# A schedule constant of a fused graph and attention kernel: MLP steps take six edge groups instead of five

## The chip, the cores and the metric

The kernel runs on one core of one Trainium2 chip. The metric is the device time of one execution in microseconds. The kernel before was timed three times: 1627.57, 1635.68 and 1631.78 us, median 1631.78. The profiled execution is the one of 1627.57 us.

## The reference

```python
xn = layernorm(x)                                   # x: 6250 x 512, float32
h = relu(xn @ W1 + b1) @ W2 + b2                    # W1: 512 x 256
gnn = h + segment_sum(h[dst], src)                  # 100,000 edges
mix = performer_attention(xn) + MLP                 # layer norm, 512 -> 512 gelu 512 -> 512
x = x + gnn + mix
out = x + haar_ffn(layernorm(x))                    # small feed-forward net on the low-pass half
```

Two things matter here. The edge sum adds, for each of 100,000 edges, one row of 256 hidden values to the row of its source node. The kernel does it on the 256 values of `relu(xn @ W1 + b1)`, before W2. The dense stages (attention, MLP, the last feed-forward part) go over the 6250 rows in 25 steps of 250 rows (two tiles of 125).

## The kernel before

**Stages.** Phase 1 (to about 430 us) computes keys and hidden rows, stores the hidden rows to DRAM (`hidden_rows`) and sorts the edges by node tile. Phase 2 (25 steps) computes the attention output. The MLP stage (25 steps, the loop `for a in range(STEPS)`) takes layer norm, the first product (`features`), GELU and the second product (`mlp2`). A short join closes it. The tail (25 steps, the loop `for b in range(STEPS)`) multiplies the edge sums by W2, closes x, normalises it and runs the last feed-forward part (`fc1`, `fc2`).

**Edge groups.** The sorted edges are cut into 440 groups (`PAIRS`), numbered n = 0 to 439, of up to 256 edges each, two halves of 128. What one group costs on the engines:

- GpSimd gathers its rows from `hidden_rows`: two indirect DMAs per unit (line 720). Two groups share a unit for n < 50; from there each group has its own, unit n - 25. There are 415 units, 830 gathers.
- ScalarE makes the one-hot matrices, a batch for four groups at a time: eight rows (line 1431) and one closing instruction (line 1435).
- TensorE multiplies the one-hots with the gathered rows: four matmuls (lines 986, 987, 987, 989), results alternately in two banks (`bank`, `turn_bank`).
- VectorE adds the result to the sums of the node tile (line 1934).

The gathered rows lie in a ring of 12 units (`RING`). A gather may start only when the group of 12 units before has been multiplied (the wait on `g_mm`, line 718).

**Where the groups run.** All engines execute fixed, hand-written orders. The groups are spread over the stages as filler between the dense products by the constants of line 108: `SECOND` groups in each step of phase 2, `MLP[a]` in step a of the MLP stage, `JOIN` = 6 in the join, and what is left over (`LAST`, line 112) over the first 21 steps of the tail. In a step they are spread over four places (`spread(count, 4)`). Five groups give 1, 1, 1, 2 and six give 1, 2, 1, 2. In an MLP step the places are behind the first `features` half, between the two `mlp2` halves, behind the second `mlp2` half, and behind the second `features` half. In a tail step they are behind the opening of the x1 sums, between `fc1` and `fc2`, between `fc2` and the x1 products, and at the end. Two groups give 0, 1, 0, 1, three 0, 1, 1, 1 and four 1, 1, 1, 1.

**GpSimd's queue.** From the second phase on GpSimd issues gathers and, for the tail, one small inverse root per step (`roots`, line 729), all in one order:

```python
            for a in range(STEPS):
                gathers(units_before(BEFORE_MLP + sum(MLP[:a])) + RING)
            gathers(units_before(BEFORE_LAST - spread(JOIN, 3)[2]) + RING)
            roots(steps[0])
            roots(steps[1])
            for b in range(1, STEPS - 1):
                gathers(units_before(BEFORE_LAST + sum(LAST[:b])) + RING)
                roots(steps[b + 1])
            gathers(UNITS)
```

`roots(steps[b + 1])` waits for the variance that VectorE takes of x1 (`x1_rows`, line 2174 is its last instruction) and is waited for by ScalarE's `scaled_half` (line 1515). In a tail step ScalarE runs `copy_llT`, `copy_accT`, `scaled_half` of the next step and `tail_gelus` (line 1509) in that order, and TensorE's `fc2` (line 1235) waits for `tail_gelus`. The x1 products are lines 1167 to 1169.

In the MLP stage VectorE's `skip_rows` (lines 2128 and 2130) adds two matrices in SBUF, 1024 values per partition.

Of the kernel before, what the change touches and what calls it, by code (L numbers as in the profile page):

```python
# [12 lines left out]
STEPS = NT // 2  # L13
# [91 lines left out]
    return [count * (i + 1) // parts - count * i // parts for i in range(parts)]  # L105


TURN, SECOND, BETWEEN, MLP, JOIN, TAIL_TURN = (6, 14, 16), [14, 10, 9, 8] + [7] * (STEPS - 4), 4, [10] + [5] * (STEPS - 1), 6, 2
BEFORE_SECOND = [sum(TURN) + sum(SECOND[:u]) for u in range(STEPS + 1)]
BEFORE_MLP = BEFORE_SECOND[STEPS] + BETWEEN  # L110
BEFORE_LAST = BEFORE_MLP + sum(MLP) + JOIN
# [2196 lines left out]
```

How the kernel before makes its waits and increments, by code:

```python
        @block.sync  # L466
# [27 lines left out]
                sp.dma_start(t[:, :], d["c_" + s]).then_inc(c_in, 16)  # L494
            for t, s in ((fb2_bc, d["L0_ffn_fc2_b"].partition_broadcast(128)), (n2g, col(d["L0_mix_n2_g"])),
                         (n2b, col(d["L0_mix_n2_b"])), (m1b, col(d["L0_mix_mlp_b1"])), (f1b, col(d["L0_ffn_fc1_b"]))):
                sp.dma_start(t[:], s, allow_slow_non_contiguous=True).then_inc(rows_in, 16)
            table_v = rows(table)
            def store_r(t):
                sp.wait_ge(r_low, t.u + 2)
                move_rows(table_v[:, t.u * 2:t.u * 2 + 2, :], parted[t.b], r_st[t.b])
            for t in each_step(1):
                sp.wait_ge(w_mm if t.u < STEPS - 1 else k_mm, t.g * 2 + 3)
                load_xt(passes[t.n + 2])
                if t.u + 2 < STEPS:
                    sp.wait_ge(hk_mm, t.u + 2)
                    load_rows(passes[t.n + 2])
                if t.u == 3:
                    sp.wait_ge(*made("q_rest"))
                    sp.dma_start(proj_w, chunks(d["L0_mix_proj_w"])).then_inc(proj_in, 16)
                store_r(t)
            def load_x2(t):
                move_rows(x2[t.b], x_d[:, t.u * 2:t.u * 2 + 2, :], x2_ld[t.b])
            sp.wait_ge(ev("rows_listed"), 1)
            for u in (0, 1):
                load_x2(Step(2, u))
            def store_y(t):
                sp.wait_ge(y_ok[t.s], t.j + 2)
                move_rows(rows(y_d)[:, t.u * 2:t.u * 2 + 2, :], y_out[:, t.s], y_st[t.s])
```

## Time and profile before

| what | value |
|---|---|
| median of 3 runs | 1631.78 us |
| the profiled execution's own time | 1627.57 us |
| its span | 1625.8 us |
| TensorE busy | 1510.1 us, 93% |
| VectorE busy | 1121.1 us, 69% |
| GpSimd busy | 987.9 us, 61% |
| ScalarE busy | 843.5 us, 52% |
| gathers on GpSimd (line 720) | 830, 819.1 us busy |

The span goes from the first to the last instruction of the profiled execution; its own time is 1.8 us more. Busy is time in which an instruction of the engine runs. Idle time that is put down to "issue" is time between two instructions in which the engine waited for no other. All times below are in microseconds from the span's start.

### The profile page before, as it was taken

Reading aid. Unit: us, or ns where it says so; the run is one execution under the profiler, and the core shown is the slowest. Engines: PE = TensorE matmul, PEld = TensorE weight load, DVE = VectorE, ACT = ScalarE, POOL = GpSimd, SP = SyncE. Lnnn points to the kernel's source line nnn. Section 1 sums busy time; section 2 is a strip of 40 time slices with the busy share of each in tenths; the row PEclk is TensorE's granted clock in tenths of the full one; section 3 lists DMA queues with packets and bytes.
Section 4 is the critical chain, followed back from the end, with each engine's and each line's share of the span. In section 5 each row is a group of like instructions: output and inputs, shape, how many; then the busy total and the mean of one; then the engine's idle time right before and its main releaser. Section 6 shows DMA issues by size and latency. Waiting matters only on the chain.

```text
span 1625.8 us, 27397 instructions
## 1 busy us (share of the span) xinstructions
PE 1510.1 (93%) x8967; PEld 1259.4 (77%) x8967; DVE 1121.1 (69%) x2498; ACT 843.5 (52%) x1936; POOL 987.9 (61%) x1057
## 2 busy tenths in 40 slices
PE   4999999999888999999999998999999996888886
PEld 3777888877767888888888886888888884666664
DVE  6898989888435557766666666676666653767776
ACT  2144555555446534444444367665666544666663
POOL 4022444334576777777777777777777773777740
PEclk8999999999889999999999998999999997999998
DMA  7024333332434665566766677788887755777752
GB/s 210 13 64 121 86 94 97 91 99 83 123 104 127 197 185 169 169 184 196 201 177 177 194 221 190 212 235 218 220 210 208 202 161 150 207 218 215 216 173 71
DMA packets 94135, 263.70 MB, mean 162 GB/s; under 512 B 24003, under 2 KB 26051, under 8 KB 93994
## 3 DMA queue, kind: packets, MB, share of 16 engines
q1 hardware_dynamic: 52938, 149.07, 30.8%
q0 software_dynamic: 41056, 112.88, 26.1%
q8 instruction: 73, 1.20, 0.3%
q14 instruction: 68, 0.56, 0.1%
HBM read 210.64 MB, written 44.90 MB: 157 GB/s over the span
## 4 chain that ended last, share of the span: by engine, by line
PE 63%; DVE 11%; POOL 10%; issue 6%; ACT 6%; DMA 3%; SPq 1%; DVEq 0%; POOLq 0%; ACTq 0%
POOL sb_weights L720 7%; DVE sb_weights L1629 4%; PE bank L1134 3%; PE bank L1036 3%; PE bank L1038 3%; PE bank L1136 3%; PE bank L1037 3%; PE bank L1135 3%; PE bank L1123 3%; PE bank L1124 3%; PE bank L1125 3%; PE bank L826 2%; PE bank L828 2%; PE bank L827 2%; PE bank L987 2%
## 5 line engine op out<-in xcount | busy, mean ns | idle before, releaser
L720 POOL DMA_INDIRECT sb_weights<-hidden_rows,sb_weights x830 | 819.1, 987 | 283.5 <-issue 227.7
L1431 ACT ACTIVATE sb_weights<-sb_const,sb_weights 128x125 f16<-128x125 f16 x880 | 266.2, 388 | 43.9 <-PE turn_bank L989 43.9
L1934 DVE TENSOR_TENSOR sb_acc<-sb_acc,bank 125x257 f32 x220 | 92.6, 421 | 191.9 <-PE bank L989 180.1
L1934 DVE TENSOR_TENSOR sb_acc<-sb_acc,turn_bank 125x257 f32 x220 | 92.6, 421 | 153.9 <-PE turn_bank L989 146.5
L1629 DVE TENSOR_TENSOR sb_weights<-sb_weights 128x512 f32<-128x512 f32 (+3 forms) x242 | 158.2, 695 | 3.4
L687 POOL TENSOR_SCALAR sb_const<-sb_const 125x2 f32<-125x2 f32 x25 | 9.2, 370 | 221.9 <-ACT sb_step L1324 221.9
L826 PE MATMUL bank<-sb_w_parts,sb_x_high 128*125 128x512 f32 (+1 forms) x400 | 139.3, 348 | 0.0
L828 PE MATMUL bank<-sb_w_parts,sb_x_low 128*125 128x512 f32 (+1 forms) x400 | 135.2, 338 | 0.0
L827 PE MATMUL bank<-sb_w_parts,sb_x_high 128*125 128x512 f32 (+1 forms) x400 | 135.0, 337 | 0.0
L1435 ACT ACTIVATE sb_weights<-sb_weights,sb_const 128x1000 f16<-128x1000 f16 x110 | 124.2, 1129 | 3.7
L1340 ACT ACTIVATE sb_step<-sb_step 125x256 f32<-125x256 f32 x100 | 47.9, 505 | 142.5 <-DVE sb_step L1800 141.8
L839 PE MATMUL bank<-sb_w_parts,sb_x_high 128*125 128x256 f32 (+1 forms) x300 | 102.0, 340 | 11.0 <-DVE sb_step L1808 8.3
L1487 ACT ACTIVATE sb_step<-bank,sb_const 128x250 f32<-128x250 f32 x100 | 50.5, 556 | 101.8 <-PE bank L1125 51.3
L1470 ACT CAST sb_gelus_high<-bank 128x500 fp32r<-128x500 f32 x25 | 14.5, 578 | 164.1 <-PE bank L1055 164.1
L841 PE MATMUL bank<-sb_w_parts,sb_x_low 128*125 128x256 f32 (+1 forms) x300 | 93.9, 313 | 0.0
L840 PE MATMUL bank<-sb_w_parts,sb_x_high 128*125 128x256 f32 (+1 forms) x300 | 93.7, 312 | 0.0
L941 PE MATMUL bank<-sb_step 125*128 125x256 f32 x400 | 90.8, 380 | 1.2 <-ACT sb_step L1408 1.2
L941 PEld LDWEIGHTS bank<-sb_step 125*128 125x128 f32 x400 | 75.2, 190 | 13.5 <-issue 2.9
L987 PE MATMUL bank<-sb_weights 128*125 128x256 f16 x440 | 85.4, 276 | 0.0
L987 PE MATMUL turn_bank<-sb_weights 128*125 128x256 f16 x440 | 85.0, 275 | 0.0
L986 PE MATMUL bank<-sb_weights 128*125 128x257 f16 x220 | 62.0, 282 | 23.1 <-ACT sb_weights L1435 10.7
L1134 PE MATMUL bank<-sb_mlp_high,sb_gelus_high 128*125 128x512 f32 x200 | 83.5, 417 | 0.0
(386 smaller groups left out, 4323.3 us busy)
## 6 DMA issues: line engine op xcount, KB each, us to landing
sb_step<-x_t SPq DMA_DIRECT2D x50, 500.0 KB, 4.2
sb_step<-x SPq DMA_DIRECT2D x51, 448.0 KB
sb_weights<-hidden_rows,sb_weights POOLq DMA_INDIRECT x830, 3.7
y_rows<-sb_step SPq DMA_DIRECT2D x25, 448.0 KB
sb_weights<-x SPq DMA_DIRECT2D x24, 448.0 KB
sb_step<-y_rows SPq DMA_DIRECT2D x17, 448.0 KB
sb_step<-z_rows SPq DMA_DIRECT2D x13, 504.0 KB
sb_weights<-z_rows SPq DMA_DIRECT2D x12, 504.0 KB
```

The costliest lines, as they stand in the source:

```text
L720: pool.indirect_dma_start(out=ring[:, r % RING * 2 + h, 0:HID], out_offset=None, in_=table, in_offset=bass.IndirectOffsetOnAxis(ap=row_of[ ...
L826: pe.matmul(bk, high, rhs(0, c), start=c == 0, stop=False)
L827: pe.matmul(bk, high, rhs(1, c), start=False, stop=False)
L828: mm = pe.matmul(bk, low, rhs(0, c), start=False, stop=c == KC - 1)
L839: pe.matmul(outs[c], high, first, start=c == 0, stop=False)
L941: mm = pe.matmul((BC, BD)[k // 2][:, (k % 2) * M:(k % 2 + 1) * M], x_in[0:P, t.b, m, k * 128:(k + 1) * 128], kpn[0:P, m, :], start=False, ...
L987: mm = pe.matmul(bk[0:P, 0:HID], one_hot, row[:, HIGH], start=False, stop=False)
L1134: pe.matmul((BC, BD)[m][0:P, :], high, w_high, start=k == 0, stop=False)
L1431: mm = act.activation(hit[q % 2][:, i, :], iota_h[:, :], ACT.Abs, bias=less_lane[:, q * BP + i // 2, i % 2:i % 2 + 1])
L1435: act.activation(hit[q % 2], hit[q % 2], ACT.Relu, scale=-1.0, bias=one_c[:, 0:1]).then_inc(hits, 1)
L1629: sort_op(dve.tensor_tensor(half(target, c, lo), a, b, op))
L1934: dve.tensor_tensor(dst, dst, (BE, BH)[n % 2][0:P, 0:RW], ALU.add).then_inc(g_add, 1)
```

## The change

The number of edge groups in MLP steps 1 to 24 goes from 5 to 6. Step 0 keeps 10. `BEFORE_LAST` is computed from it (364 becomes 388), and so is `LAST`, the groups of the tail: before 76 over 21 steps (3, 4, 3, 4, 4, 3, ...), after it 52 (2, 2, 3, 2, 3, 2, 3, ..., 3). All engines take their loops from these lists: GpSimd's gathers, ScalarE's one-hots, TensorE's groups and VectorE's additions.

```diff
-TURN, SECOND, BETWEEN, MLP, JOIN, TAIL_TURN = (6, 14, 16), [14, 10, 9, 8] + [7] * (STEPS - 4), 4, [10] + [5] * (STEPS - 1), 6, 2
+TURN, SECOND, BETWEEN, MLP, JOIN, TAIL_TURN = (6, 14, 16), [14, 10, 9, 8] + [7] * (STEPS - 4), 4, [10] + [6] * (STEPS - 1), 6, 2
```

## Rows read from the trace of the kernel before

**Rows 1.** The page's part 1: busy us, share of the span, instructions.

```profile
PE 1510.1 (93%) x8967; PEld 1259.4 (77%) x8967; DVE 1121.1 (69%) x2498; ACT 843.5 (52%) x1936; POOL 987.9 (61%) x1057
```

**Rows 2.** Stretches: length, busy PE, PEld, DVE, ACT, POOL, clock, DMA share, GB/s.

```profile
1000.00:1334.00 334.00, 334.00 (x2406) 291.50 (x2404) 219.73 (x365) 204.96 (x451) 254.08 (x254) 1.00 0.77 207
1334.00:1369.00 35.00, 23.31 (x99) 15.55 (x97) 8.28 (x20) 13.31 (x35) 12.28 (x14) 0.89 0.57 169
1369.00:1593.00 224.00, 195.74 (x1064) 145.79 (x1065) 157.19 (x419) 138.64 (x325) 145.31 (x153) 0.98 0.66 193
```

**Rows 3.** GpSimd's gathers grouped, in 1000 to 1150, 1150 to 1200, 1200 to 1331 us.

```profile
L720 POOL DMA_INDIRECT sb_weights<-hidden_rows,sb_weights x117 | 114.6, 980 | 35.7 <-issue 32.9 <-PE bank L989 1.5 <-PE turn_bank L989 1.2
...
L720 POOL DMA_INDIRECT sb_weights<-hidden_rows,sb_weights x40 | 37.9, 948 | 12.4 <-issue 11.3 <-PE bank L989 0.8 <-PE turn_bank L989 0.3
...
L720 POOL DMA_INDIRECT sb_weights<-hidden_rows,sb_weights x96 | 100.8, 1050 | 31.8 <-issue 26.5 <-PE turn_bank L989 3.0 <-PE bank L989 2.4
```

**Rows 4.** Line 720: gathers up to 1000, up to 1150, landing times in 1000 to 1345.

```profile
L720 POOL DMA_INDIRECT sb_weights<-hidden_rows,sb_weights x433: 940/946/3291, 427.2 to 1000.0; - x145
...
L720 POOL DMA_INDIRECT sb_weights<-hidden_rows,sb_weights x549: 940/946/3291, 427.2 to 1149.0; - x183
...
DMA to landing us min/median/max: 2.7/4.1/7.1
```

**Rows 5.** Timeline of two MLP steps: start, duration, engine, line, what.

```profile
1214.28 1.22 DVE L2128 TENSOR_TENSOR sb_step<-sb_step 125x1024 f32<-125x1024 f32 x1
...
1228.05 1.22 DVE L2128 TENSOR_TENSOR sb_step<-sb_step,sb_weights 125x1024 f32<-125x1024 f32 x1
...
1214.37 1.94 POOL L720 DMA_INDIRECT sb_weights<-hidden_rows,sb_weights  x1 [0.30 <-issue]
```

**Rows 6.** Timeline from the MLP stage's last groups through the join.

```profile
1333.45 0.27 PE L986 MATMUL bank<-sb_weights 128*125 128x257 f16 x1
...
1333.89 0.27 PE L986 MATMUL turn_bank<-sb_weights 128*125 128x257 f16 x1
...
1362.54 0.72 POOL L729 TENSOR_TENSOR sb_step<-sb_step,sb_const 125x2 f32<-125x2 f32 x1 [11.62 <-DVE sb_step L2174]
1373.42 0.69 POOL L729 TENSOR_TENSOR sb_step<-sb_step,sb_const 125x2 f32<-125x2 f32 x1 [10.17 <-DVE sb_step L2174]
...
1368.72 0.68 ACT L1515 ACTIVATE sb_step<-turn_bank,sb_step 125x512 f32<-125x512 f32 x1
```

**Rows 7.** Timeline of GpSimd: roots of the tail.

```profile
1386.91 0.72 POOL L729 TENSOR_TENSOR sb_step<-sb_step,sb_const 125x2 f32<-125x2 f32 x1
...
1397.79 0.73 POOL L729 TENSOR_TENSOR sb_step<-sb_step,sb_const 125x2 f32<-125x2 f32 x1
...
1407.38 0.72 POOL L729 TENSOR_TENSOR sb_step<-sb_step,sb_const 125x2 f32<-125x2 f32 x1
...
1594.43 0.69 POOL L729 TENSOR_TENSOR sb_step<-sb_step,sb_const 125x2 f32<-125x2 f32 x1 [9.42 <-DVE sb_step L2174]
1603.36 0.69 POOL L729 TENSOR_TENSOR sb_step<-sb_step,sb_const 125x2 f32<-125x2 f32 x1 [8.23 <-DVE sb_step L2174]
```

**Rows 8.** Timeline of one pass of the tail's loop.

```profile
1436.05 0.27 PE L989 MATMUL bank<-sb_weights 128*125 128x257 f16 x1
...
1436.59 0.95 POOL L720 DMA_INDIRECT sb_weights<-hidden_rows,sb_weights  x1 [1.02 <-PE bank L989]
...
1438.88 0.71 POOL L729 TENSOR_TENSOR sb_step<-sb_step,sb_const 125x2 f32<-125x2 f32 x1
...
1440.88 1.13 PE L1235 MATMUL bank<-sb_step 128*125 128x256 f32 x4 [0.42 <-ACT sb_step L1509]
...
1442.42 0.47 PE L1167 MATMUL bank<-sb_w_parts 128*125 128x512 f32 x1
...
1445.07 0.40 PE L1169 MATMUL turn_bank<-sb_w_parts 128*125 128x512 f32 x1
```

## The prediction

> **What bounds the kernel now.** I read the page first, then the stretches, then one engine at a time. TensorE is 93% busy and GpSimd only 61% [rows 1]; read alone, that says "TensorE bounds, GpSimd has room". By stretch it is more particular [rows 2]. In the MLP stage (1000 to 1334 us) TensorE is busy for all 334 us at a clock of 1.00, the upper of its two levels, and waits for nothing. In the join (1334 to 1369) it is busy 23.3 of 35 us, and in the tail (1369 to 1593) 195.7 of 224: both wait on something.
>
> GpSimd's 61% misleads. It issues 830 gathers, two for each unit of one or two groups. In 1000 to 1150 us it issued 117 of them in 114.6 us busy and 35.7 us "idle", nearly all of it "issue", time in which it waits for nobody [rows 3]: (114.6 + 35.7) / 117 = 1.285 us a gather, or 2.57 us a group. From 1150 to 1200 us none of them is long, and it is (37.9 + 12.4) / 40 = 1.258 [rows 3]. At that pace it is always working. What a stage needs of it:
>
> - MLP: the step is 13.8 us (1214.28 to 1228.05) [rows 5]; 5 groups want 10 gathers, 12.6 to 12.9 us. GpSimd keeps up and refills the ring of 12 units.
> - Tail: the interval between two root instructions on GpSimd is 10.88 us where 4 units lie between them (1386.91 to 1397.79) and 9.59 us where 3 do (1397.79 to 1407.38) [rows 7]. Eight gathers at 1.26, plus the root's 0.72 and its gaps, are about 10.9: a step with 4 groups is bound by GpSimd. Six gathers would need only 8.4, so the 9.59 has another cause: a loop over four engines, below.
>
> **The change part by part.** Work is neither added nor removed. MLP steps 1 to 24 take 6 groups, not 5 (the quarter before the second half of mlp2 gets 2 for 1), so 24 groups leave the tail: 76 become 52, over 21 steps (3 or 4 become 2 or 3). Every group takes its two gathers, 8 one-hot rows in batches of 4, and its addition along.
>
> *TensorE in the MLP.* A group is four matmuls, 0.44 us (from 1333.45, where one begins, to 1333.89, where the next does) [rows 6]. 24 x 0.44 = 10.6 us, all on the path, as TensorE is full there. The step would want 13.8 + 0.44 = 14.24 us.
>
> *GpSimd in the MLP.* Twelve gathers a step want 12 x 1.285 = 15.4 us, or 15.1 at the quicker pace. Both are over 14.24: the ring, which was gaining, drains. What counts is then gather numbers. The 433rd gather starts at 1000.00, the 549th at 1149.02 [rows 4], and until then GpSimd hardly waited, so these stay. The last group of the MLP stage is the 382nd (n = 381) after the change; its unit is n - 25 = 356, its second gather the 714th. It starts at 1149.02 + 165 x 1.285 = 1361.0 and lands 4.1 us later (the median [rows 4]): 1365.1. Now the stage's last group (n = 357) starts at 1333.89 [rows 6]. So the MLP stage ends 31.2 us later, of which 10.6 is TensorE's own work and some 20 is waiting for rows. Bounds: at 1.258 a gather the 714th lands at 1360.7; at 1.341 (next paragraph) at 1374.4.
>
> *Which pace.* The mean gather of 1200 to 1331 us takes 1.050 us, not 0.948 [rows 3]: over 96 gathers 9.8 us more, which is one long gather in each step. That of 1214.37 took 1.94 us; it began 0.09 us into VectorE's two-operand add of 1214.28, and ended 0.81 after its end [rows 5]. If one gather in every step meets it, twelve take 12 x 1.258 + 0.99 = 16.1 us, 1.341 each; the 1.285 holds a collision in some steps, not all. Where the collisions fall once GpSimd sets the pace can't be read off; I keep the mean of a stretch in which GpSimd ran freely and leave the other as a bound. The Trainium skill ("SBUF — State Buffer", section "SBUF: two separate sides") says that GpSimd and such a VectorE instruction take a shared port pair as a whole, and that a DMA whose descriptors GpSimd writes waits for the end of VectorE's instruction. By that rule the pace is 1.285 or 1.341 according to where gathers fall under the add: the sum below, or one 9.3 us higher; the trace agrees with the rule for the gather named.
>
> *The join.* Roots of step 0 stand on GpSimd's queue behind all gathers to unit 372, the 746th. Now that point (the 698th) is passed at 1350.9, as GpSimd sits idle for 11.6 us before the first root at 1362.54 and 10.2 before the next [rows 6]. This is the slack that the change spends. The 746th would start at 1361.0 + 32 x 1.285 = 1402.1 and end at 1403.1; a root of 0.72 makes 1403.9 for ScalarE's first scaled half, which is now at 1368.72 [rows 6]. Through TensorE alone it would come at 1368.72 + 31.2 = 1399.9, so the gather queue is 4.0 us later and decides: the tail starts 35.2 us late (29.9 to 44.5 by the two paces). TensorE's groups of the join wait for nothing more, as in its 18 us GpSimd delivers 7 units and 6 are asked.
>
> *The tail.* The loop, read in one pass [rows 8]: last group of a step at 1436.05, its ring slot frees the pair of gathers that starts at 1436.59, the root at 1438.88 stands behind them, ScalarE's scaled half and GELU follow, then fc2 on TensorE at 1440.88, a group, and the x1 products from 1442.42; the last of these starts at 1445.07 and the last matmul of the next group could at 1445.62, so once round is 9.57 us. VectorE's way from the x1 products to the root's input ends at the same time, so it is no shortcut. A step with 2 groups loses the group between fc2 and the products: 9.57 - 0.44 = 9.13. An interval late in the tail, without gathers, bears it out: 8.93 us with no group at all (1594.43 to 1603.36) [rows 7]. Now 20 intervals (1386.91 to 1594.43) take 207.5 us. After: 10 with three groups at 9.55 and 10 with two at 9.13, 186.8. Gain 20.7. Bounds: 8.6 each, which is TensorE's own 9.1 busy us per step (195.7 over 21.5 steps) less 1.14 groups, gives 207.5 - 172 = 35.5; 9.6 each gives 15.5. Ahead of these, the first interval (13.5 us, ten gathers between two roots) holds eight and a shorter loop: gain 1.1.
>
> *Hidden.* VectorE's additions and ScalarE's one-hots in the MLP: both engines are at or below 66% there [rows 2], and while TensorE waits for rows they have more room; uncovered, the sixth addition would cost about what TensorE's group does, once more 10 us in all. Their part in the tail is saved where ScalarE wasn't the limit, so it brings nothing either.
>
> **Sum.** +35.2 - 1.1 - 20.7 = +13.4 us on the profiled execution's 1627.57 (span 1625.8): 1641.0, 0.8% more. That execution is the fastest of three, 4.2 under their median; on the median it is 1645.
>
> **The rivals.**
> 1. *Forecast*: GpSimd sets the pace of the MLP stage and spends the join's slack; the tail gives a part back. 1640 to 1652 around 1645.
> 2. *A collision in each step*: +9.3 more, 1654. For it: one long gather in each step from 1200 us on. Against: none between 1150 and 1200 [rows 3].
> 3. *The tail doesn't shorten*: ScalarE or the loads of sums set 10.4 us anyway; +35.2, 1667. Against it: the intervals follow the number of gathers.
> 4. *About the same*: the tail falls towards TensorE's own 8.6 us a step (+35.2 - 1.1 - 35.5 = -1.4). For it: with 2 groups less hangs on GpSimd's queue. Against: the loop of [rows 8] has no group to spare but one. 1630 to 1639; the clean pace of 1.258 alone (+29.9 - 21.8 = +8.1) is the lower end of the first case.
> 5. *Faster*: the gathers keep pace, the MLP stage costs just TensorE's 10.6 and the join nothing, the tail gives 21.8: -11.2, 1621. It decides from 14.24 / 6 = 2.37 us a group; the best stretch has 2 x 1.258 = 2.52, so little speaks for it beyond an error of mine in the counting.
>
> **How the numbers follow.** Chances: 0.50 for the first, 0.14 for the second, 0.07 for the third, 0.22 for the fourth, 0.07 for the fifth. 0.5% (8 us) is about what a measurement of this kernel can tell from no change. Faster 0.07, same 0.22, slower 0.71. The likeliest case gives 1645; its own range is 1640 to 1652. The range for 8 in 10 takes in the fourth case's lower end, 1630, and the second with the slow bound of the tail, 1662; it leaves out the fifth and most of the third.
>
> **What would show it.** In the changed kernel's profile: TensorE waits for gathered rows in the MLP stage, some 15 to 25 us in all and from about 1150 us on; the MLP step about 15.4 us; GpSimd without any wait for a freed slot from there to the first root, which comes near 1403 with no idle time before it; roots in the tail 9.1 to 9.6 us apart, whether 2 or 3 groups lie between. The prediction is wrong if the MLP step is near 14.3 (GpSimd keeps up), if the first root waits for VectorE as it does now (then there was slack left), or if roots in the tail stay 10 us or more apart.

## The result, and the profile after

The changed kernel takes 1658.07 us (median of 4) against 1629.67 for the kernel before (4 runs): ratio 1.0156, 95% interval 1.0128 to 1.0185. The two medians are 28.4 us apart; the ratio rests on 23 runs of the changed kernel and gives some 25 us, which is the figure used below. The forecast was slower, at 1645 (+13.4 us); the measured time lies in the range for 8 in 10 and outside the likeliest case's own 1640 to 1652. The profiled execution of the changed kernel took 1655.74 us, its span 1653.9: 28.1 more than the span before.

The page's part 1 of the changed kernel; beside [rows 1] hardly a digit moved, so it doesn't tell where 28 us went:

```profile
PE 1516.4 (92%) x8967; PEld 1261.3 (76%) x8967; DVE 1119.1 (68%) x2498; ACT 846.1 (51%) x1936; POOL 985.8 (60%) x1057
```

The changed kernel by stretch (MLP stage, join, tail; columns as in [rows 2]). TensorE was busy for all of the MLP stage before; now it is idle for 20 of 369 us. The tail is shorter:

```profile
1000.00:1369.00 369.00, 348.56 (x2474) 299.95 (x2472) 224.27 (x386) 226.22 (x504) 283.41 (x282) 0.99 0.72 197
1369.00:1414.00 45.00, 29.10 (x125) 19.33 (x122) 9.50 (x22) 13.22 (x34) 31.15 (x33) 0.78 0.67 189
1414.00:1622.00 208.00, 182.52 (x977) 136.49 (x978) 150.31 (x401) 120.58 (x272) 96.78 (x106) 0.98 0.59 178
```

What TensorE waited for between 1000 and 1369 us in the changed kernel (who, for whom: us in total, times, longest), where the kernel before waited for next to nothing. The first and third rows are gathered rows that had not landed:

```profile
PE bank L986 <- DMA sb_weights<-hidden_rows,sb_weights: 10.8, 7, 2.7
PE bank L986 <- issue: 4.1, 5, 2.2
PE turn_bank L986 <- DMA sb_weights<-hidden_rows,sb_weights: 4.0, 3, 2.4
PE bank L986 <- ACT sb_weights L1435: 1.4, 1, 1.4
```

These waits are not the whole cost on TensorE. Between its first and last `skip_rows` below, the changed kernel takes 28.1 us longer than half6, a kernel of the experiments that runs the same 2453 matmuls there with fewer gathers. Of these, 20.3 are idle time and 7.8 are time in which TensorE counts as busy. A part of the 7.8 is a lower clock. After a wait of 2.50 us for gathered rows that ended at 1218.28 the granted clock fell, and from 1220 to 1222 it was 0.50, the lower level. After one of 2.68 us that ended at 1345.02 it was 0.50 again, from 1346 to 1349. The rest of the 7.8 was not resolved. The first row is the changed kernel, the second half6, the third the first slow stretch:

```profile
992.43:1361.95 369.52, 344.90 (x2453) 296.55 (x2452) 222.83 (x385) 231.13 (x515) 283.63 (x283) 0.99 0.73 200
```

```profile
998.30:1339.75 341.45, 337.11 (x2453) 295.40 (x2452) 222.18 (x385) 229.39 (x515) 145.00 (x153) 1.00 0.59 166
```

```profile
1220.00:1222.00 2.00, 2.00 (x6) 1.61 (x5) 1.97 (x3) 0.45 (x1) 1.70 (x2) 0.50 0.51 94
```

GpSimd's gathers in the changed kernel: up to 1369 us the number so far, and those of 1150 to 1369 us as a group. The 714th starts at 1368.0, and the mean interval is (169.0 + 50.9) / 167 = 1.317 us:

```profile
L720 POOL DMA_INDIRECT sb_weights<-hidden_rows,sb_weights x714: 940/946/3202, 425.4 to 1368.0; - x179
...
L720 POOL DMA_INDIRECT sb_weights<-hidden_rows,sb_weights x167 | 169.0, 1012 | 50.9 <-issue 46.9 <-PE turn_bank L989 3.4 <-PE bank L989 0.6
```

The join of the changed kernel, against [rows 6], from its timeline: the last MLP group, the 746th gather, the first root with no idle time ahead of it, TensorE's wait for the third load of edge sums, and ScalarE's first scaled half:

```profile
1371.67 0.27 PE L986 MATMUL turn_bank<-sb_weights 128*125 128x257 f16 x1
...
1408.22 0.95 POOL L720 DMA_INDIRECT sb_weights<-hidden_rows,sb_weights  x1 [0.30 <-issue]
1409.19 0.73 POOL L729 TENSOR_TENSOR sb_step<-sb_step,sb_const 125x2 f32<-125x2 f32 x1
...
1411.90 1.07 PE L1159 MATMUL bank<-sb_const,sb_step 125*128 125x125 f32 x4 [8.46 <-DMA sb_step<-sb_acc]
...
1414.15 0.67 ACT L1515 ACTIVATE sb_step<-turn_bank,sb_step 125x512 f32<-125x512 f32 x1
```

That load in the chain of work that ended last (start, time on the chain, what):

```profile
1397.59 14.18 DMA sb_step<-sb_acc
```

The tail of the changed kernel, against [rows 7]: the ends of the 20 intervals, and two intervals with what stands in the longer one. With two units between roots it is 9.23 us (1448.63 to 1457.86), with three 10.43 (to 1468.29). In the longer one GpSimd sits idle for 2.35 us until the group at 1460.37 frees a slot of the full ring, then works off six gathers ahead of the root:

```profile
1429.84 0.73 POOL L729 TENSOR_TENSOR sb_step<-sb_step,sb_const 125x2 f32<-125x2 f32 x1
...
1448.63 0.72 POOL L729 TENSOR_TENSOR sb_step<-sb_step,sb_const 125x2 f32<-125x2 f32 x1
...
1457.86 0.71 POOL L729 TENSOR_TENSOR sb_step<-sb_step,sb_const 125x2 f32<-125x2 f32 x1
...
1460.37 0.28 PE L989 MATMUL turn_bank<-sb_weights 128*125 128x257 f16 x1
...
1460.93 1.01 POOL L720 DMA_INDIRECT sb_weights<-hidden_rows,sb_weights  x1 [2.35 <-PE turn_bank L989]
...
1468.29 0.73 POOL L729 TENSOR_TENSOR sb_step<-sb_step,sb_const 125x2 f32<-125x2 f32 x1
...
1621.82 0.69 POOL L729 TENSOR_TENSOR sb_step<-sb_step,sb_const 125x2 f32<-125x2 f32 x1 [8.68 <-DVE sb_step L2174]
```

**The balance of the spans.** First scaled half: 1414.15 - 1368.72 = +45.4. From it to the root of 1429.84: 15.7 us, before 18.2, -2.5. The 20 intervals: 192.0, before 207.5, -15.5. The rest to the end: 32.1, before 31.4, +0.7. Sum +28.1.

### The profile page after: what moved, and what is told of

Its sections match the earlier page's. It is cut to its first block, busy times and chain, and to the rows that moved or that the text cites. A ratio compares the mean times of both kernels' runs of the same rounds, so it can differ in the third digit from the quotient of the medians.

```text
span 1653.9 us, 27397 instructions
## 1 busy us (share of the span) xinstructions
PE 1516.4 (92%) x8967; PEld 1261.3 (76%) x8967; DVE 1119.1 (68%) x2498; ACT 846.1 (51%) x1936; POOL 985.8 (60%) x1057
## 4 chain that ended last, share of the span: by engine, by line
PE 56%; DVE 11%; ACT 9%; POOL 9%; issue 7%; DMA 7%; SPq 0%; DVEq 0%; POOLq 0%; ACTq 0%
POOL sb_weights L720 6%; DVE sb_weights L1629 4%; ACT sb_weights L1431 4%; DMA sb_weights<-hidden_rows,sb_weights 3%; PE bank L1036 3%; PE bank L1037 3%; PE bank L1038 3%; PE bank L1134 2%; PE bank L1135 2%; PE bank L1136 2%; PE bank L826 2%; PE bank L828 2%; PE bank L827 2%; PE bank L941 2%; PE turn_bank L987 2%
## 5 line engine op out<-in xcount | busy, mean ns | idle before, releaser
L839 PE MATMUL bank<-sb_w_parts,sb_x_high 128*125 128x256 f32 (+1 forms) x300 | 101.5, 338 | 11.3 <-DVE sb_step L1808 8.6
```

What stands on the lines that cost most here:

```text
L839: pe.matmul(outs[c], high, first, start=c == 0, stop=False)
```

## The experiments

What lies ahead of the MLP stage takes up to 13 us more or less from one profiled execution to the next (step 1's `skip_rows` starts between 986.8 and 1000.2 us), so stages are compared by their lengths. "MLP" is the time from VectorE's `skip_rows` of step 1 to that of step 24 (23 steps), "join" from there to ScalarE's first scaled half, "tail" the 20 intervals of roots. The ratio is to the kernel before, which ran beside each. An experiment's added code shifts the line numbers in its rows a little (L2136 and L2182 of half6 are the additions of `skip_rows` and the last instruction of `x1_rows`, L1161 of join14 and late3 is L1159).

| kernel | ratio (95%) | MLP | join | tail |
|---|---|---|---|---|
| before | 1 | 332.1 | 44.1 | 207.5 |
| changed | 1.0156 (1.0128 to 1.0185) | 369.5 | 52.2 | 192.0 |
| half5 | 0.9915 (0.9886 to 0.9944) | 332.9 | 44.7 | 198.5 |
| half6 | 0.9944 (0.9922 to 0.9967) | 341.5 | 45.3 | 189.1 |
| mlp55 | 1.0028 (1.0007 to 1.0048) | 349.3 | 45.3 | 195.4 |
| nocol6 | 1.0085 (1.0051 to 1.0118) | 354.5 | 50.8 | 191.8 |
| look6 | 1.0090 (1.0059 to 1.0121) | 367.6 | 45.2 | 189.3 |
| late3 | 0.9981 (0.9961 to 1.0001) | 332.5 | 44.7 | 207.5 |
| zlate6 | 1.0127 (1.0100 to 1.0154) | 369.9 | 46.8 | 192.0 |
| zlate5 | 0.9989 (0.9969 to 1.0010) | 333.2 | 42.3 | 207.4 |
| join14 | 0.9958 (0.9937 to 0.9979) | 332.9 | 50.8 | 198.4 |
| join14z | 0.9926 (0.9897 to 0.9954) | 331.3 | 44.1 | 198.5 |
| join14h | 0.9892 (0.9868 to 0.9916) | 331.7 | 44.6 | 194.6 |

### Half the gathers, with five and with six groups (half5, half6)

```diff
-                    for h in (0, 1):
+                    for h in ((0, 1) if r < HALF_FROM else (0,)):      # HALF_FROM = 215
                         pool.indirect_dma_start(
...
-                    pe.wait_ge(gathered[r % RING], 32 * (r // RING + 1))
+                    pe.wait_ge(gathered[r % RING], gather_count(r))
```

> The kernel before, but from unit 215 on (the start of the MLP stage) each unit gathers only its first half of 128 rows: one indirect DMA for a unit instead of two, so the second half of each group multiplies stale rows of the ring (that part of the sum is left out in effect). Everything else is unchanged: all groups, matmuls, one-hots and additions. Theory (GpSimd's gather pace bounds the tail of the kernel before, TensorE bounds its MLP stage): MLP step stays 13.8 us, roots in the tail with 4 groups between come 10.1 us apart instead of 11.1, total 10 to 18 us less than before. Rival (TensorE, ScalarE and VectorE set the tail's pace): within 3 us of before. It is the base for half6.

> The changed kernel with the same halved gathers from unit 215 on (second halves left out as in half5). Theory (the loss of the change is GpSimd's gather pace and what follows from it): against half5 the MLP stage costs only TensorE's 10.6 us more (step 14.2 to 14.3), no wait for rows, the first root waits for VectorE again, the tail gives 8 to 14 us back: half6 within 5 us of half5 and some 40 us under the changed kernel. Rival (the loss comes from the order on TensorE, ScalarE and VectorE, such as one-hot batches in the way of GELUs): half6 stays 20 us or more over half5.

This is the deciding pair. With half the gathers the same change costs next to nothing: medians 1620.90 and 1622.37 us, against some 25 us with all gathers. The MLP stage grows by 8.6 us, which is 23 groups of 0.37, and no longer by 37. In half6's MLP stage the step is 14.2 us (two additions of `skip_rows` 24 steps in, timeline of VectorE), and the first root waits for VectorE again, as in [rows 6], now for 14.61 us:

```profile
1325.54 1.22 DVE L2136 TENSOR_TENSOR sb_weights<-sb_weights 125x1024 f32<-125x1024 f32 x1
...
1339.75 1.22 DVE L2136 TENSOR_TENSOR sb_step<-sb_step 125x1024 f32<-125x1024 f32 x1
...
1377.96 0.72 POOL L737 TENSOR_TENSOR sb_step<-sb_step,sb_const 125x2 f32<-125x2 f32 x1 [14.61 <-DVE sb_step L2182]
```

The rival, that the order on the other engines costs the time, falls: half6 has the changed kernel's order. The pair takes away GpSimd's issues and the bytes of the gathers together, so by itself it does not say which of the two was too much. The bytes are unlikely: the changed kernel moved less in its MLP stage than the kernel before (197 against 207 GB/s, DMA engines 0.72 against 0.77 busy), and nocol6 below moved more, 208 GB/s, at a quicker pace of gathers. half5 also shows the tail of the kernel before to be bound by gathers in part: 207.5 becomes 198.5 with the same groups.

### Six groups in half of the steps (mlp55)

```diff
-[10] + [5] * (STEPS - 1)
+[10] + [6] * 12 + [5] * (STEPS - 13)
```

> Six groups in MLP steps 1 to 12 only, five in 13 to 24; the tail takes 64. Theory (gathers can't keep up at 6, and recover at 5): waits for rows up to about step 12, some 5 us, then none; ring ahead again by some 10 us at the stage's end, tail starts 14 to 18 us late and gives 8 to 11 back: 4 to 9 us over before. Rival (each group moved costs the same wherever it stands): half of the change's loss, 14 us over before.

Measured +4.6 us by the ratio. TensorE waits 10.6 us for rows ("issue" rows of that line included), all before step 14; the last ten steps take 13.8 us again. Half of the groups moved costs a fifth of the loss. That is not because the MLP stage suffers less per group: it grows by 17.2 us, nearly half of the changed kernel's 37.4. The difference is behind it. GpSimd is ahead again at the stage's end, so the join grows by 1.2 us and not by 8.1, and the tail gives back 12.1 of the changed kernel's 15.5. So the rival misses by what the join and the tail do, and the waits for rows were twice what was expected.

### The gathers and VectorE's additions (nocol6)

```diff
-                dve.tensor_tensor(z, z, y3[t.u % 3][0:P], ALU.add).then_inc(zadd, 1)
+                dve.tensor_tensor(z[:, :, 0:8], z[:, :, 0:8], y3[t.u % 3][0:P, :, 0:8], ALU.add).then_inc(zadd, 1)
...
-                own3(dve.tensor_tensor(z, z, mb2_bc[0:P, :].unsqueeze(1).to_broadcast([P, 2, D]),
+                own3(dve.tensor_tensor(z[:, :, 0:8], z[:, :, 0:8], mb2_bc[0:P, 0:8].unsqueeze(1).to_broadcast([P, 2, 8]),
```

> The changed kernel with VectorE's two additions of skip_rows in the MLP stage cut to 8 of 512 columns (it leaves out the skip connection and the second MLP bias for the other columns); all gathers, groups and matmuls stay. Theory (what makes a gather take more than its 1.25 us is mostly these two-operand adds in SBUF): mean gather interval in the MLP stage from 1.317 to between 1.25 and 1.28, MLP stage 6 to 10 us shorter, still bound by the gathers (steps of 15.0 to 15.3 us, not 14.2); total 5 to 10 us under the changed kernel. Rival (the gathers are slowed by something else, such as the memory): interval stays 1.31, total within 2 us of the changed kernel.

The same 165 intervals (549th to 714th gather) took 206.8 us, 1.253 each, against 217.3. The gathers of 1141 to 1348 us as a group, in nocol6: mean 948 ns, not 1012.

```profile
L720 POOL DMA_INDIRECT sb_weights<-hidden_rows,sb_weights x166 | 157.4, 948 | 50.6 <-issue 47.5 <-PE turn_bank L989 1.8 <-PE bank L989 1.2
```

So what lengthens a gather is these two-operand additions. The MLP stage is 15.0 us shorter and the total about 12 by the ratios, more than expected: 10.5 us came in these 165 intervals and 4.3 in the 116 ahead of them, which the expectation left out. But at 1.253 us a gather the stage is still 13.0 us longer than half6's: without these collisions six groups remain too many.

### No gathers in flight in the join (look6, late3)

look6, on the changed kernel:

```diff
-            gathers(units_before(BEFORE_LAST - spread(JOIN, 3)[2]) + RING)
+            gathers(units_before(BEFORE_LAST) + 2)
             roots(steps[0])
             roots(steps[1])
             for b in range(1, STEPS - 1):
-                gathers(units_before(BEFORE_LAST + sum(LAST[:b])) + RING)
+                gathers(units_before(BEFORE_LAST + sum(LAST[:b])) + 4)
```

(The calls in the MLP stage are capped at the same `units_before(BEFORE_LAST) + 2`.)

> The changed kernel, but on GpSimd the first two roots stand behind only the gathers that the join and the tail's first step need (to unit 364, not 372), and each later root behind gathers to 4 units ahead, not 12. No gather is then in flight when the third load of edge sums (SBUF to SBUF, 13 partitions) runs: it took 14.2 us in the changed kernel and 6.5 in the one before. Theory (gathers in flight slow that load, and it, not the root, starts the tail): the load takes 6 to 8 us, ScalarE's first scaled half comes 7 to 8 us earlier than 1414, total 5 to 9 us under the changed kernel, still 18 to 24 over before. Rival (the load is slow for another reason): within 2 us of the changed kernel.

It gained 7.0 us in the join and 2.6 in the tail, 11 by the ratios, more than the 5 to 9 expected. Its first root also comes without gathers ahead of it, so look6 alone does not tell the load from the root. look6's load, its first root, and the load's consumer: 6.8 us from 1403.12 to 1409.89, where the changed kernel took 14.3.

```profile
1403.12 0.91 SPq L471 DMA_DIRECT2D sb_step<-sb_acc  x1
...
1405.48 0.72 POOL L729 TENSOR_TENSOR sb_step<-sb_step,sb_const 125x2 f32<-125x2 f32 x1 [10.69 <-DVE sb_step L2174]
...
1409.89 0.62 PE L1159 MATMUL bank<-sb_const,sb_step 125*128 125x125 f32 x4 [1.66 <-DMA sb_step<-sb_acc]
```

late3, on the kernel before, is the counter-test:

```diff
+            gathers(units_before(BEFORE_LAST - spread(JOIN, 3)[2]) + RING - 3)
+            pool.wait_ge(deg_tr, 3)
             gathers(units_before(BEFORE_LAST - spread(JOIN, 3)[2]) + RING)
             roots(steps[0])
```

(The calls in the MLP stage are capped at the same three units less.)

> The kernel before, with the last three units' gathers (six DMAs) ahead of the first root held back until TensorE has transposed the second step's degrees (about 1360 us), so that they are in flight while the third load of edge sums runs. The root then comes near 1368 us, which alone would delay ScalarE's first scaled half by under 1 us. Theory (gathers in flight slow that load): load and start of its consumer 9 to 14 us apart instead of 6.6, first scaled half 3 to 7 us later, total 2 to 8 us over before. Rival (the 14.2 us of the changed kernel had another cause): load stays under 7.5, total within 2 us of before.

The theory failed. Six gathers were issued from 1365.43 to 1371.68, over the load of 1366.37, and its consumer started at 1373.74: 7.4 us. The total can't be told from before.

```profile
1366.37 0.91 SPq L471 DMA_DIRECT2D sb_step<-sb_acc  x1
```

```profile
1373.74 1.07 PE L1161 MATMUL bank<-sb_const,sb_step 125*128 125x125 f32 x4 [6.09 <-DMA sb_step<-sb_acc]
```

So six gathers beside the load do not slow it much. What differs is what was in flight ahead of it: in the changed kernel the five loads of stored rows (504 KB each, 2.52 MB) are issued from 1390 to 1396 while gathers run all the time. Busy share of the DMA engines and GB/s (the last two columns): before, 1353 to 1367 us, then the changed kernel, 1390 to 1412 and 1397 to 1404 us of it:

```profile
1353.00:1367.00 14.00, 5.93 (x12) 1.88 (x10) 2.48 (x8) 3.81 (x10) 0.72 (x1) 0.88 0.77 222
```

```profile
1390.00:1412.00 22.00, 9.17 (x20) 3.58 (x19) 2.61 (x8) 3.81 (x10) 15.32 (x17) 0.66 0.89 241
...
1397.00:1404.00 7.00, 5.90 (x9) 1.57 (x7) 1.76 (x6) 3.81 (x10) 5.48 (x6) 0.50 0.99 252
```

14 us at 222 GB/s are 3.1 MB, 22 us at 241 are 5.3 MB. By queue (packets, MB, share of the engines), the loads' own queue moved 3.09 MB in both windows, and in the changed kernel the gathers' queue moved 2.19 MB beside it, about 17 gathers of 128 rows of 1 KB. They are on another queue, but on the same DMA engines. In the changed kernel's window:

```profile
q1 hardware_dynamic: 1008, 3.09, 51.2%
q0 software_dynamic: 804, 2.19, 38.1%
```

The reading is that the small load waits for the large ones ahead of it, and these take longer while gathers share the engines. The next pair tests it.

### The small load ahead of the large ones (zlate6, zlate5)

```diff
+            fetch_sums(steps[2])
             sp.wait_ge(*made("fc1_product"))
             sp.wait_ge(late_in, 5 * 16 + 1)
             for t in steps[-4:]:
                 z_stored(t)
             for u in range(5):
                 load_z(u)
-            for t in steps[2:4]:
-                fetch_sums(t)
+            fetch_sums(steps[3])
```

> The changed kernel with one move on the queue that loads: the third load of edge sums is issued ahead of the five loads of stored rows (504 KB each), not behind them. Theory (the 14.3 us from that load's issue to its consumer in the changed kernel was the DMA engines working off 2.5 MB of rows, which they shared with 17 gathers; held-back gathers alone in the run before didn't do it): the load's consumer on TensorE waits for nothing, ScalarE's first scaled half comes right after the first root, some 42 us behind the last MLP group's place less 4: tail starts about 4 us earlier, total 2 to 6 us under the changed kernel. Rival (the load is slow by itself beside gathers): wait stays over 5 us, total as the changed kernel.

> The kernel before with the same move. Theory: the 3.6 us for which TensorE waited for that load in the join go, first scaled half 31 us instead of 34.5 behind the last MLP group; total 2 to 4 us under before. Rival: nothing changes, as the root or the rows are then as late.

zlate6: TensorE has no wait for that load any more (its consumer has no idle time in front), although gathers are in flight all the time. The join is 5.4 us shorter (some 5 by the ratios), and what starts the tail now is the first root, which follows the 746th gather without a gap, with ScalarE waiting for it:

```profile
1408.12 0.59 PE L1159 MATMUL bank<-sb_const,sb_step 125*128 125x125 f32 x4
...
1412.54 0.94 POOL L720 DMA_INDIRECT sb_weights<-hidden_rows,sb_weights  x1 [0.31 <-issue]
1413.49 0.74 POOL L729 TENSOR_TENSOR sb_step<-sb_step,sb_const 125x2 f32<-125x2 f32 x1
...
1414.27 0.69 ACT L1515 ACTIVATE sb_step<-turn_bank,sb_step 125x512 f32<-125x512 f32 x1 [3.88 <-POOL sb_step L729]
```

So in the changed kernel the load came some 4 us after the root and decided. look6 took away the gathers and zlate6 the large loads ahead; either removes most of the delay, so it takes both. zlate5: the join is 1.8 us shorter, not the 3.5 expected, and the total can't be told from before.

### Groups in the join instead (join14, join14z, join14h)

In the kernel before, GpSimd has time to spare in the join, and TensorE too. join14, on the kernel before:

```diff
-..., [10] + [5] * (STEPS - 1), 6, 2
+..., [10] + [5] * (STEPS - 1), 14, 2
+JOINT = (2, 2, 10)                     # in place of spread(JOIN, 3)
...
-            gathers(units_before(BEFORE_LAST - spread(JOIN, 3)[2]) + RING)
+            gathers(units_before(BEFORE_LAST) + 5)
             roots(steps[0])
+            gathers(units_before(BEFORE_LAST) + 8)
             roots(steps[1])
             for b in range(1, STEPS - 1):
-                gathers(units_before(BEFORE_LAST + sum(LAST[:b])) + RING)
+                gathers(units_before(BEFORE_LAST + sum(LAST[:b])) + 9)
```

(The calls in the MLP stage are capped at `units_before(BEFORE_LAST) + 5`, and ScalarE makes one batch of one-hots more between the copies of the first two steps' degrees.)

> The kernel before with eight of the tail's groups put into the join instead, all at the place where TensorE waits for the stored rows to be loaded back (join 2, 2, 10 groups instead of 2, 2, 2; tail 68), and GpSimd's queue changed: gathers to 5 units ahead before the first root, to 8 before the second, 9 ahead in the tail, instead of 12. MLP stage unchanged at 5. Theory (GpSimd idles in the join and binds the tail, TensorE idles in the join): the join costs 0 to 3 us, 20 intervals of roots in the tail take 192 to 197 us instead of 207.5, total 6 to 12 us under before. Rival (the gathers between the roots slow the load of sums, or additions and one-hots in the join take what is gained): within 3 us of before.

The tail gave 9.1 us, less than expected, and the join took 6.7 more, most of it the same wait for the same load, 8.90 us against 3.64 before:

```profile
1380.03 1.07 PE L1161 MATMUL bank<-sb_const,sb_step 125*128 125x125 f32 x4 [8.90 <-DMA sb_step<-sb_acc]
```

join14z adds the move of the load from zlate6:

> The kernel with 14 groups in the join (2, 2, 10) and the same move of the load. Theory: the 8.9 us for which TensorE waited for the third load of sums there go, first scaled half 8 to 9 us earlier; total 12 to 18 us under before, the best so far. Rival (the rows of the five loads become the new wait): 5 to 9 us under before, as without the move.

The wait is gone and the join back at 44.1 us with its eight more groups; 12 us under before. In its tail, intervals with six gathers are 9.4 to 9.7 us and those with eight 11.3 to 11.4. join14h deals the gathers out singly (`half_gather` issues the first of a unit's two gathers alone):

```diff
-                gathers(units_before(BEFORE_LAST + sum(LAST[:b])) + 9)
+                due = 2 * (units_before(BEFORE_LAST) + 9) + sum(LAST) * 2 * b // (STEPS - 4)
+                gathers(due // 2)
+                if due % 2:
+                    half_gather(due // 2)
```

> The kernel with 14 groups in the join and the load moved, with the tail's gathers dealt evenly: 6 or 7 gathers between two roots (6.48 on average), where it had 6, 6, 6, 8. Theory (an interval with eight gathers is bound by GpSimd at 8 x 1.25 + 0.72 and its gaps, 11.4 us; one with seven isn't): the 11.4 us intervals go, all between 9.4 and 10.2, 20 intervals take 192 to 195 us instead of 198.5, total 3 to 6 us less, 15 to 18 under before. Rival (the fourth group itself costs the 11.4): intervals as they were, 12 under before.

The 20 intervals take 194.6 us and none is over 10.4. join14h runs 1612.74 us (median of 6) against 1630.87, ratio 0.9892: faster than both kernels, by some 18 and 43 us.

## Why the prediction was right in direction, and where it missed

- **GpSimd's pace binds the MLP stage at six groups: shown.** half6 takes away only gathers and the loss goes. The stage grew by 37.4 us where the sum put its end 31.2 later, 10.6 of them TensorE's own work and some 20 waiting. The split was 8.6 of own work (half6 less half5), 20.3 idle and 7.8 in which TensorE counted as busy without doing more, a term that the prediction did not have. The remaining 0.8 is half5 less before.
- **The pace was mis-sized.** The step "the mean of a stretch in which GpSimd ran freely", 1.285 us, became 1.317, and the 549th gather was 1.7 us late: the 714th at 1368.05, 7.0 after the 1361.0 of the sum. The bound of 1.341 held. nocol6 shows the cause, collisions with VectorE's additions. In the join, where `skip_rows` doesn't run, the 32 gathers up to the 746th came 1.255 us apart. The Trainium skill ("SBUF — State Buffer", section "SBUF: two separate sides") has GpSimd and such an instruction exclude each other; nocol6's 1.253 agrees.
- **The join's slack is spent: right; its end was mis-sized.** The first root came at 1409.19 without idle time, 6.1 after the sum's 1403.1. But the step "the gather queue is 4.0 us later and decides" failed: it compared that queue with TensorE alone and left out the load of sums. The load had 6.6 us before and 14.3 in the changed kernel, as gathers shared the DMA engines with the large loads ahead of it, and it decided, 4.2 us later than what the root alone would give (1414.15 against 1409.97). Together 45.4 instead of 35.2.
- **The tail gives back less.** Of the 20.7, 15.5 came. Intervals with two units were as said (9.13 predicted, 9.14 to 9.29). Those with three were put at 9.55 from the loop of one pass. Of the seven with six gathers two fit (9.54 and 9.59), and five took 10.42 to 10.50, which is most of the miss. This is also the one sign of being wrong that the prediction named and that came: roots 10 us or more apart. The loop was read from the last group of a step; with a full ring and three units due, the wait starts at the step's middle group and has three pairs behind it. But the ring is only 0.3 of the 0.9: look6, which gathers less far ahead, still has 10.1 there, and so has half6 with half the gathers. So the rest isn't gathers. In the changed kernel, look6 and half6 the short intervals with three units are those in which a batch of one-hots closes (line 1435) 6.1 us behind the root; in the long ones it closes later or not at all. That is a lead; no run tests it. The trace of before already had two intervals of 10.1 without any gather (1574.20 to 1594.43), beside the 8.93 that the prediction took.
- **The terms.** +45.4 - 2.5 - 15.5 + 0.7 = +28.1 against +35.2 - 1.1 - 20.7 = +13.4: 10.2 us more from the start of the tail, 5.2 more from the tail, 0.7 from the end, and 1.4 less from the first interval. Both large terms missed in the same direction, so the forecast is less than half of the measured change of the span.
- **The rivals.** A collision in each step was between: 1.317 lies past the middle from 1.285 to 1.341. "The tail doesn't shorten" held for a quarter of the gain. A tail at TensorE's own 8.6 us a step is out, as no interval of the 20 was under 9.14. That gathers keep pace is out.

## What to carry to other kernels

Before moving work between stages, cost it on every queue it occupies, in the pace of a stretch where that queue ran without waiting: an engine at 61% busy was the bound here. Slack that a queue has at a seam is spent first and invisibly; what is then new in flight there also delays transfers that didn't wait before, so read the loads of the seam too. Filler belongs where both the filler's engine and its feeder idle: eight groups in the join gained 7 us, 12 with the small load moved ahead and 18 with the gathers dealt evenly too, where 24 groups in the full stage lost 25.

## What was not expected of the hardware

In the changed kernel's MLP stage TensorE's granted clock fell to its lower level, 0.50, twice more than in the kernel before: after waits of 2.50 and 2.68 us for gathered rows. These waits cost more than their length.

A load of sums from SBUF to SBUF, 6.6 us from issue to consumer, took 14.3 behind 2.5 MB of loads that shared the DMA engines with gathers (engines 0.99 busy at 252 GB/s), and only 7.4 with gathers beside it that started after those loads. Issued ahead of them it cost no wait at all.
